# The first count of one tile of each head, on VectorE instead of ScalarE, in a top-64 threshold search

**Profiler page.** The page is one execution under the profiler, slowest core; times in us unless marked ns, Lnnn a source line. Parts: engine busy times, 40 slices in busy tenths (PEclk is TensorE's granted clock), DMA queues, the critical chain, the costliest instruction groups (busy, mean ns, idle before and its releaser), DMA issues. The chain is left out here.

```text
span 3737.6 us, 57123 instructions
## 1 busy us (share of the span) xinstructions
PE 3030.9 (81%) x15333; PEld 1254.9 (34%) x15554; DVE 2781.3 (74%) x6999; ACT 2424.2 (65%) x3507; POOL 1183.8 (32%) x3750
## 2 busy tenths in 40 slices
PE   6999799867777777777777777119999999999879
PEld 1577444332222222222222222003333333333354
DVE  3466555649999999999999999786666666666516
ACT  2466222249999999999999999105555555555420
POOL 0111000037777777777777777100000000000000
PEclk9799899969999999999999999559999999999889
DMA  0000100036000000000000000000000000000000
GB/s 20 7 1 0 51 1 0 0 86 206 22 1 1 0 0 0 0 0 0 0 0 0 0 0 1 0 24 11 20 10 19 10 19 10 19 10 10 13 19 12
DMA packets 25683, 56.59 MB, mean 15 GB/s; under 512 B 5800, under 2 KB 13528, under 8 KB 25416
## 3 DMA queue, kind: packets, MB, share of 16 engines
q1 hardware_dynamic: 25544, 55.12, 5.2%
HBM read 34.20 MB, written 14.02 MB: 13 GB/s over the span
## 5 line engine op out<-in xcount | busy, mean ns | idle before, releaser
L1782 DVE SCALAR_TENSOR_TENSOR b_em<-banks,b_e 128x512 f32<-128x512 f32 x1024 | 650.4, 683 | 331.9 <-ACT b_e L1713 195.4
L1270 DVE MAX8 f_cand<-banks 128x8 f32<-128x256 f32 x2048 | 761.4, 416 | 90.7 <-PE banks L1152 82.8
L1713 ACT ACTIVATE b_e<-banks 128x512 f32<-128x512 f32 x1024 | 536.8, 605 | 443.7 <-PE banks L1618 344.4
L1262 DVE TENSOR_SCALAR_CACHE_REDUCE f_s<-banks 128x2048 f32<-128x2048 f32 x256 | 580.9, 2269 | 16.9 <-PE banks L1152 16.9
L1152 PE MATMUL banks<-f_k,f_q 128*128 (+1 forms) x2003 | 555.7, 422 | 27.3 <-DMA f_k<-parts_k 14.3
L1169 PE MATMUL banks<-f_ones,f_reject 128*128 128x512 bf16 x1016 | 375.4, 387 | 205.5 <-DVE f_cand L1270 194.1
L1212 ACT ACTIVATE f_unused<-f_s,nt 128x2048 bf16<-128x2048 f32 x256 | 508.8, 1988 | 18.2 <-DVE f_s L1262 18.1
L1226 ACT ACTIVATE f_s<-f_s,nt 128x2048 bf16<-128x2048 f32 x256 | 508.9, 1988 | 3.6 <-POOL nt L1407 3.6
L1220 ACT ACTIVATE f_unused<-f_s,f_b1s 128x2048 bf16<-128x2048 f32 x256 | 508.9, 1988 | 3.2 <-POOL f_b1s L1389 3.2
L1641 PE MATMUL banks<-b_e,b_v 128*32 128x512 f32 x2048 | 490.6, 598 | 0.0
L1642 PE MATMUL banks<-b_em,b_v 128*32 128x512 f32 x2048 | 490.6, 598 | 0.0
(11 more groups left out here) (377 smaller groups left out, 4525.0 us busy)
## 6 DMA issues: line engine op xcount, KB each, us to landing
b_km<-stacks_k SPq DMA_DIRECT2D x16, 288.0 KB
b_q<-stacks_q SPq DMA_DIRECT2D x16, 288.0 KB
b_kt<-stacks_k SPq DMA_DIRECT2D x16, 288.0 KB
f_q<-parts_q SPq DMA_DIRECT2D x27, 128.0 KB
f_k<-parts_k SPq DMA_DIRECT2D x27, 128.0 KB
stacks_q<-f_q SPq DMA_DIRECT2D x3, 1152.0 KB
stacks_k<-f_k SPq DMA_DIRECT2D x3, 1152.0 KB
f_q<-f_q SPq DMA_DIRECT2D x3, 896.0 KB
```

Source lines behind the costliest of these rows:

```text
L1262: dve.tensor_scalar(s[t % RING][:], ps[:, 0:NB].rearrange("p a k -> p (a k)"), 1.0, None, ALU.mult, ALU.max, accum_out=mx_all[:, t:t + 1]) ...
L1270: dve.max(cand[t % 2][:, 8 * n:8 * n + 8], ps[:, NB + n // 2, (n % 2) * PART:(n % 2 + 1) * PART]).then_inc(near_read, 1)
L1713: act.activation(e[j % KEPT][:], ps[:, M_BANK[j % BATCH]], ACT.Exp).then_inc(exp_done, 1)
L1782: dve.scalar_tensor_tensor(out=em[j % KEPT][:], in0=ps[:, T_BANK[j % BATCH]], scalar=0.0, in1=e[j % KEPT][:], op0=ALU.is_ge, op1=ALU.mult) ...
```

**Old kernel.**

- median of 3 runs: 3736.61 us (3735.43 to 3740.03)
- profiled execution: time, span: 3739.32 us, 3737.6 us
- busy over the span: PE, DVE, ACT, POOL: 81%, 74%, 65%, 32%
- the search, first to last third guess (POOL): 827.1 to 2348.4 us

**Task.**

```python
attn = jnp.einsum('bhqd,bhkd->bhqk', q, k) / math.sqrt(DK)      # 16 heads, DK = 8, T = 2048
dense = jnp.einsum('bhqk,bhkd->bhqd', jax.nn.softmax(attn, axis=-1), v)
_, idx = jax.lax.top_k(attn, TOPK)                               # TOPK = 64
...
attn_sp = jnp.where(keep, attn, jnp.float32(-1000000000.0))
sparse = jnp.einsum('bhqk,bhkd->bhqd', jax.nn.softmax(attn_sp, axis=-1), v)
out = gate * dense + (1.0 - gate) * sparse
```

**Modification.** Tile 7 of each head (`OWN`) gets its first count from VectorE, which compares the moved scores with the negated guess (`t0`), and adds up how many are at or above it. It does so at the start of iteration t, after the move of tile t and before the largest of tile t-3. ScalarE leaves out `count0` for this tile. A count of c stands for a sign sum of 2c - T; GpSimd allows for that in `step1`, and with one more instruction in `step2` of that tile.

```diff
+    OWN = 7
+
...
-    set_up = sem("f_setup")
+    set_up, opposite = sem("f_setup"), sem("f_opposite")
...
-        c2 = tb("f_c2s", [P, H1 * NT])
+        c2, t0 = tb("f_c2s", [P, H1 * NT]), tb("f_t0", [P, H1])
...
-                    count0(h, i, first and i == 0)
+                    if i != OWN:
+                        count0(h, i, first and i == 0)
...
+            def count0(t):
+                dve.wait_ge(opposite, 1)
+                dve.wait_ge(s_moved, t + 1)
+                dve.wait_ge(c0_done, t)
+                dve.tensor_scalar(unused[0][:], s[t % RING][:], t0[:, t // NT:t // NT + 1], None, ALU.is_ge, ALU.add,
+                                  accum_out=c0[:, t % NT:t % NT + 1]).then_inc(c0_done, 1)
...
+                if t < H1 * NT and t % NT == OWN:
+                    count0(t)
                 if 0 <= done < H1 * NT:
                     limit(done)
                     rank(done, 0)
...
-                two(u[:], c0[:, i:i + 1], T + 2.0 * AIM, 1.0, ALU.add, ALU.mult)
+                if i == OWN:
+                    two(u[:], c0[:, i:i + 1], 2.0, 2.0 * AIM, ALU.mult, ALU.add)
+                else:
+                    two(u[:], c0[:, i:i + 1], T + 2.0 * AIM, 1.0, ALU.add, ALU.mult)
...
+                if i == OWN:
+                    two(c0[:, i:i + 1], c0[:, i:i + 1], 2.0, -float(T), ALU.mult, ALU.add)
                 two(over[:], c1[:, i:i + 1], -WANT, 1.0, ALU.add, ALU.mult)
...
+            pool.tensor_scalar(t0[:], nt0[:, OWN::NT], -1.0, 0.0, ALU.mult, ALU.add).then_inc(opposite, 1)
+            pool.wait_ge(opposite, 1)
             two(sd0[:], sd0[:], 4.0 * AIM * STEP, 0.0, ALU.mult, ALU.add)
```

**Forecast.** ScalarE paces the threshold search, but its next count waits for GpSimd and VectorE's next tile comes late: 2.35 - 0.15 - 0.9 = 1.3 us a head, 16 x 1.3 = 21, 3736.6 + 21 = 3758 us; range 3741 to 3769 us.

**After the run.** Slower: a run takes 0.77% more time than it did.

| | before | after |
|---|---|---|
| median, 4 runs each | 3738.14 us (3735.43 to 3740.03) | 3764.81 us (3764.2 to 3773.11) |
| profiled execution: time, span | 3739.32 us, 3737.6 us | 3764.98 us, 3763.3 us |
| ScalarE busy over the span | 2424.2 us | 2398.1 us |
| VectorE busy over the span | 2781.3 us | 2818.0 us |
| search: ScalarE's first first count to its last third count (starts) | 814.2 to 2348.8 us, 1534.6 us | 809.9 to 2373.7 us, 1563.8 us |

The ratio is 1.0077 (95% interval 1.006 to 1.0095): 26.7 us slower. The search itself is 29.2 us longer between the two profiled executions; it began 4.3 us earlier in the one after (over the five kernels profiled here it begins between 809.9 and 814.2 us), and the part behind it is 0.8 us longer.

A forecast was written before the change was run, and what follows sets the result against it.

The forecast's parts named there:

- The free slot on ScalarE: Threshold search, slot of the dropped first count: about 0.25 us gained, 1.7 us becomes a wait for GpSimd's threshold.
- The late move: VectorE in the search: the new pass adds 2.35 us to one iteration, so it delivers the next tile late.
- The size: Whole kernel: ScalarE's first count starts about 1.3 us later in each of 16 heads, 21 us in all.
- the lead of VectorE: Search: the moved tile is ready 0.9 us before ScalarE's first count of it, which absorbs part of the delay.
- the step that each head meets VectorE in the same state: Between heads: VectorE regains its lead within a few tiles, so each of 16 heads loses the same 1.3 us.
- The first two terms: VectorE's iteration with the new pass: 2.35 us more with readback, of which 0.1 to 0.3 us falls into idle time.
- The counter-case: VectorE's new pass runs as fast as the 1.23 us conversion; its delay shrinks to 1.2 us, nearly hidden: about 3741 us.

**Why the prediction was right, and which step missed.**

**The free slot on ScalarE is worth nothing: right.** The prediction said that ScalarE, freed of one 1.99 us pass per head, could start its next pass only about 0.25 us sooner, because GpSimd ended the third guess just then. With that pass taken off ScalarE and nothing of its length put on VectorE, the kernel took 3735.47 us against 3735.61 us, and ScalarE's waits for GpSimd rose from 3.6 to 31.5 us. Of the 0.25 us, 0.12 us is the hand-over, from the end of GpSimd's instruction (1338.33) to the start of the pass that waits for it (1338.45), so about 0.15 us was gained, and GpSimd's additional instruction in tile 7 cost 0.17 us of waiting two tiles later in most heads.

**The late move is the main cause: right.** It said that VectorE's pass delays the move of the next tile past the moment at which ScalarE wants it. With VectorE's pass added and ScalarE's work left as it was, the kernel was 26.1 us slower, which is the whole of the change's 26.7 us within the uncertainty, and ScalarE's waits for the move rose from 18.1 to 41.5 us. With a quarter of the pass it was not slower at all (0.9994, 0.9985 to 1.0004), so what counts is the pass less VectorE's slack, not VectorE's busy time.

**The size: 21 us forecast, 26.7 us measured; the lead of VectorE was mis-sized, and the step that each head meets VectorE in the same state missed.** The forecast took 1.3 us a head: 2.35 us of pass, less 0.15 us of idle time, less a lead of 0.9 us, by which the moved tile is ready before ScalarE's first count of it. The first two terms hold: in the changed kernel the iteration with the pass took VectorE 8.12 us (1335.90 to 1344.02), where one with the same steps took 5.95 us before (1523.76 to 1529.71), 2.17 us more.

```profile
1523.76 0.07 DVE L1262 DVE_READ_ACCUMULATOR f_s<-banks 128x1 f32 x1
```

The lead does not hold. Worked out from the timelines, in us for the 16 heads, it is the start of ScalarE's first count less the end of VectorE's move; the last row is how long ScalarE stood idle before the first count of tile 8:

```
kernel before, lead at tile 8      0.24 0.13 0.13 0.13 0.13 0.92 0.92 0.91 0.13 0.13 0.91 0.92 0.91 0.92 0.92 0.91
kernel before, lead at tile 7      1.30 1.03 1.03 1.03 1.01 0.99 0.94 0.91 1.03 1.03 1.04 0.99 0.97 0.93 0.89 0.90
pass alone added, lead at tile 7   1.31 1.03 0.52 0.13 0.45 0.94 0.45 0.91 0.45 1.03 0.27 0.77 0.45 0.91 0.47 0.89
pass alone added, idle at tile 8   0.51 1.26 1.76 2.14 1.82 1.35 1.83 1.37 1.83 1.26 2.02 1.51 1.83 1.39 1.81 1.39
```

The pass comes between the moves of tiles 7 and 8, so the lead at tile 7 counts. With the pass alone added it is 0.64 us on average after the first head, where the kernel before had 0.98 us. VectorE needs 8.11 us from one move's end to the next, ScalarE 5.95 us for its three passes, and a hand-over takes 0.13 us, the least that stands in the table: 8.11 - 5.95 - 0.64 + 0.13 = 1.65 us a head. The last row has 1.64 us on average after the first head and 25.1 us in all, of the 26.0 us by which the search grew. The same sum gives each head but the first within 0.02 us: 1.25 us where the lead is 1.03 us, 2.15 us where it is 0.13 us. So VectorE does not come to each head in the same state, as the forecast took it to: late in one head, it often has a smaller lead at the next. The forecast also left out the hand-over. What moves the lead from head to head is open; no run tested it. The 0.13 us at tile 8 of six heads before the change is not a smaller reserve: VectorE's iteration takes 7.1 us there, not about 6.0 us, with 1.27 us of idle time in one that was read (before 1620.76), which the pass would have filled.

**The counter-case did not come.** It was a pass as fast as a conversion of the same size, 1.23 us, with the time at about 3741 us. The pass took 2346 ns. The Trainium skill, page "VectorE: DVE Perf Modes", section "The perf-mode tier table (the rule you actually need)", lists a `tensor_scalar` on 2048 fp32 elements in SBUF at the doubled rate, 1227 ns. The measurement decides against that for the form with an accumulated sum. The Trainium skill, page "SBUF — State Buffer", section "Who interferes with whom", leaves just that form out of those that enter a two-port mode, and by that the trace agrees.

**What to carry to other kernels.**

Before work is moved off the busiest engine, ask what its next instruction waits for: if that comes only when the slot ends anyway (0.25 us earlier here), the freed time turns into a wait. The engine that takes the work must have slack in the very iteration in which it comes, not on average: VectorE had 0.30 us of idle time per tile, enough for 2.3 us per 16 tiles, and still delivered 2.17 us late once a head. Read such a reserve over all repetitions, and do not take it for fixed: VectorE's lead just before the pass was 0.98 us on average without the pass and 0.64 us with it.

**What was not expected of the hardware.**

VectorE's comparison with an accumulated sum, f32 in SBUF to bf16, took 2346 ns for 2048 elements and 746 ns for 512. This is 1600 / 1536 = 1.04 ns an element and about 213 ns fixed. The move of the same size from PSUM, with an accumulated maximum, takes 2269 ns. So reading SBUF instead of PSUM and writing half the bytes brought no speed here.
